# Reordering one engine's k sum against the modulation rows, and waiting earlier for the routing constants

## The diff under test

In the prologue of GpSimd's program `add_k(t)` moves behind `rest_of_mod` of the same tile; before, it stood ahead of it. The order around it was: power of tile t+1, k sum of t, low parts of t, power of t+2. It is: power of tile t+1, low parts of t, k sum of t, power of t+2. This holds for the k sums of tiles 1, 2 and 3; that of tile 4 comes behind the power of tile 6. Apart from it, VectorE and TensorE wait for the routing constants ahead of step 0 and no longer inside step 1.

```diff
@@ gpsimd
                     add_k(0, True)
                     inverse_std(2)
-                    add_k(1, False)
                     for e in range(B):
                         rest_of_mod(B + e, e)
                     with pool.Fori(2, GA + 1) as t:
+                        add_k(t - 1, False)
                         inverse_std(t + 1)
-                        add_k(t, False)
                         for e in range(B):
                             rest_of_mod(B * t + e, e)
                     inverse_std(GA + 2)
-                    add_k(GA + 1, False)
+                    for t in (GA, GA + 1):
+                        add_k(t, False)
@@ vector
+            dve.wait_ge(route_consts, ROUTE_CONSTS)
             for i in range(TG - 1):
-                if i == 1:
-                    dve.wait_ge(route_consts, ROUTE_CONSTS)
                 step(i)
@@ tensor, step
                 transpose_qz(i + 1)
-                if i == 1:
-                    pe.wait_ge(route_consts, ROUTE_CONSTS)
@@ tensor
             pe.wait_ge(router_in, 16)
+            pe.wait_ge(route_consts, ROUTE_CONSTS)
             for i in range(TG - 1):
                 step(i)
```

## What the kernel has to compute

```python
mod = silu(c) @ wmod                       # 6 rows of 512 for each batch entry: sa ca ga sb cb gb
h = layernorm(x) * (1 + ca) + sa
q = elu(h @ Wq.T) + 1;  k = elu(h @ Wk.T) + 1;  v = h @ Wv.T      # 16 heads of 32
kv = einsum('bhtd,bhte->bhde', k, v)
z = 1 / (einsum('bhtd,bhd->bht', q, k.sum(tokens)) + 1e-6)
x = x + ga * (einsum('bhtd,bhde,bht->bhte', q, kv, z) @ Wo.T)
h = layernorm(x) * (1 + cb) + sb
x = x + gb * top2_of_8_experts(h)          # each expert: x @ Wa[e] @ Wb[e], rank 128
```

## Where the time went without the edit

| | |
|---|---|
| time, median of 3 | 428.79 us (428.5 to 429.08) |
| the profiled execution | 429.08 us, span 427.2 us |
| granted TensorE clock, mean | 0.995 |
| TensorE busy | 406.7 us, 95% |
| VectorE busy | 342.9 us, 80% |
| GpSimd busy | 186.9 us, 44% |
| ScalarE busy | 162.1 us, 38% |
| share of the chain that ended last | TensorE 56%, VectorE 26%, issue 8%, ScalarE 4%, DMA 4%, GpSimd 1% |

### One profiled run, no edit

One profiled execution on the slowest core, in us unless ns is written; L12 is line 12 of the kernel. 1 busy time (PEld: TensorE's weight loads), 2 busy tenths in 40 slices (PEclk: granted clock), 3 DMA queues, 4 the chain that ended last, 5 costly groups with the idle time before them and its releaser, 6 DMA issues.

```text
span 427.2 us, 6912 instructions
## 1 busy us (share of the span) xinstructions
PE 406.7 (95%) x2131; PEld 326.0 (76%) x2131; DVE 342.9 (80%) x738; ACT 162.1 (38%) x338; POOL 186.9 (44%) x225
## 2 busy tenths in 40 slices
PE   5999999999999999999999899889999999999996
PEld 2578888886878888888777678668878888886886
DVE  6779999989888999999999896867637637638796
ACT  1836666534323432332433322223443443442201
POOL 0055555223553754674661523162465474452211
PEclk9999999999999999999999999989999999999999
DMA  7999800242041032111232935124244245133934
GB/s 274 389 387 395 327 0 12 87 198 98 17 150 46 26 49 28 31 44 25 39 55 57 395 29 195 29 76 145 56 141 151 62 145 173 46 123 86 379 131 146
DMA packets 27091, 55.99 MB, mean 131 GB/s; under 512 B 6638, under 2 KB 7022, under 8 KB 26289
## 3 DMA queue, kind: packets, MB, share of 16 engines
q1 hardware_dynamic: 21712, 43.21, 30.5%
q0 software_dynamic: 4192, 10.26, 7.9%
q10 hardware_dynamic: 1152, 2.10, 1.3%
HBM read 40.70 MB, written 16.70 MB: 134 GB/s over the span
## 4 chain that ended last, share of the span: by engine, by line
PE 56%; DVE 26%; issue 8%; ACT 4%; DMA 4%; POOL 1%; ACTq 0%; SPq 0%; DVEq 0%; POOLq 0%
PE bank L1536 18%; PE bank L1714 4%; DMA x_blk<-h_rows,meta_blk 3%; PE bank L1755 3%; PE bank L1756 3%; PE bank L1782 3%; PE bank L1791 2%; PE bank L1792 2%; PE bank L1705 2%; PE bank L1797 2%; PE bank L1515 2%; DVE bn L1024 2%; PE bank L1521 2%; PE bank L1599 2%; DVE den L1165 1%
## 5 line engine op out<-in xcount | busy, mean ns | idle before, releaser
L1536 PE MATMUL bank<-w_hi,hT_hi 128*128 128x512 f32 x188 | 55.2, 415 | 0.0
L1536 PE MATMUL bank<-w_lo,hT_hi 128*128 128x512 f32 x188 | 50.7, 391 | 0.1
L1536 PE MATMUL bank<-w_hi,hT_lo 128*128 128x512 f32 x188 | 50.5, 390 | 0.0
L539 POOL TENSOR_SCALAR var_eps<-mean_var 128x1 f32<-128x1 f32 x24 | 14.6, 607 | 76.2 <-DVE mean_var L1027 75.8
L1536 PEld LDWEIGHTS bank<-w_lo,hT_hi 128*128 128x128 f32 x188 | 35.2, 188 | 8.4 <-DVE w_lo L1052 0.5
L1536 PEld LDWEIGHTS bank<-w_hi,hT_lo 128*128 128x128 f32 x188 | 35.2, 188 | 7.9 <-DVE hT_lo L1048 0.3
L637 POOL DMA_INDIRECT parts<-y_blk,meta_blk x23 | 24.0, 1043 | 39.0 <-DVE y_blk L1287 35.3
L560 POOL TENSOR_TENSOR k_acc<-k_acc,k_sb 128x512 f32<-128x512 f32 x14 | 24.7, 1764 | 30.9 <-DVE k_sb L1077 30.9
L1536 PEld LDWEIGHTS bank<-w_hi,hT_hi 128*128 128x128 f32 x188 | 32.8, 189 | 6.4 <-issue 1.4
L1043 DVE SCALAR_TENSOR_TENSOR h<-h,rstd,mods 128x512 f32<-128x512 f32 x24 | 23.6, 982 | 8.8 <-POOL rstd L541 8.4
L629 POOL DMA_INDIRECT x_blk<-h_rows,meta_blk x23 | 23.5, 1024 | 14.1 <-DMA meta_blk<-slots 8.6
(11 more groups left out here) (231 smaller groups left out, 1014.4 us busy)
## 6 DMA issues: line engine op xcount, KB each, us to landing
xq<-x SPq DMA_DIRECT2D x18, 256.0 KB, 4.1
wmod_raw<-wmod SPq DMA_DIRECT2D x4, 1024.0 KB, 15.1
part<-parts SPq DMA_DIRECT2D x16, 256.0 KB, 5.6
out<-xq SPq DMA_DIRECT2D x15, 256.0 KB, 2.4
wmod_raw<-wmod SPq DMA_DIRECT2D x4, 512.0 KB, 5.3
wo_f<-wo SPq DMA_DIRECT2D x2, 1024.0 KB, 11.0
wa_raw<-wa SPq DMA_DIRECT2D x1, 2048.0 KB, 17.3
wb_raw<-wb SPq DMA_DIRECT2D x1, 2048.0 KB, 20.0
```

Of the source, the lines that this page charges most:

```text
L1536: last = mm(dst, part[:, cols(k)], w_of(k), start=(part is hi and w_of is w_hi_of and k == 0), stop=(part is passes[2][0] and w_of is pass ...
```

## Timing with the edit

The edit cost 0.6% of the run time.

The changed kernel took 431.69 us (median of 6, 429.91 to 432.38) against 428.65 us before on the same chips: a ratio of 1.006, 95% interval 1.0045 to 1.0077, or about 3.0 us slower. The kernel before was traced in one of its longer executions (429.08 us, span 427.2 us), so the shift is read at the same instruction of two traces and not from the spans.

What follows compares the result with a forecast made beforehand. TensorE and an equally tight loop through VectorE, ScalarE and GpSimd bound prologue tiles 1 to 4; 428.8 + 2.6 (k sums) + 0.2 (earlier wait) = 431.6 us, taken as 431.3 for a possibly shorter k sum, range 429.8 to 432.5.

Steps and rivals of the forecast that it cites:

- The main cause: Prologue tiles: the k sum, 1.74 us, put between low parts and next tile's power, makes TensorE wait for h.
- the k sums' own delay: Prologue: about 0.9 us at each of three powers (tiles 3, 4, 5) behind a moved sum, +2.6 us.
- the spare time of h: Tiles 1 to 4: h is done at 64.69 us, TensorE transposes it at 65.36, so 0.67 us to spare.
- a small gain: One modulation sum per tile loses its stretch (0.74 to 1.79 us); only 0.2 us counted, as the high part awaits ScalarE.
- 1.74 - 0.67 - 0.2: Each TensorE wait: k sum less spare time of h less the counted gain, about 0.9 us.
- The fourth k sum: Prologue: it delays only phi_k of tile 5, by about 1 us, where TensorE has room.
- TensorE's early wait: Ahead of step 0: constants done at 115.05 us, TensorE starts at 114.22; stall 0.9 us, counted as 0.2 us.
- VectorE's early wait: Ahead of step 0: VectorE gets there later than 115.05 us, when the constants are done, and pays nothing.
- The way to the other side: Prologue: freed 1.05 us per tile passes ScalarE whole, k sum costs little; 428.0 us; chances: faster 0.04, within 0.2% 0.07.

## Looking back

### Why the prediction was right, and which of its terms were mis-sized

The forecast was 431.3 us, in a range of 429.8 to 432.5, and the change took 431.69 us (428.65 before on the same chips), so +3.0 us where +2.5 was forecast. The direction and the main cause were right. That the size came so near is partly luck: the k sums' own delay was forecast at 2.6 us and is 1.8 us, and two effects that the forecast didn't have, a stretch at half clock and an overlap of VectorE and GpSimd, made up for it.

**The main cause.** GpSimd's k sum, 1.7 us long, was moved from a stretch in which GpSimd idled to the place between the low parts of the modulation rows and the power that the next tile's h waits for. That is a closed loop through VectorE, ScalarE, GpSimd and TensorE, as tight as TensorE's own work. With that move alone the kernel took 430.32 us against 428.27 for the kernel before, measured beside it, and TensorE, which had no gap there before, waited 0.50 to 0.54 us for h in each of three tiles. With the k sum one place further, behind the power, those waits were gone and the time was 429.39 us against the same 428.27. The forecast said just this mechanism.

**Its size.** I forecast 0.9 us for each of three tiles, 2.6 us in all. The traces show 0.5 us per tile (the tile took 11.23 us and not 10.73) and 1.8 us at the end of the prologue. The step that failed is the sum for each tile, the k sum less the spare time of h less a small gain, "1.74 - 0.67 - 0.2": it added the whole k sum to the path. The k sum did take 1.75 us there, but the power behind it then ran in 0.57 us and not 0.92, at a time when VectorE stood waiting and no longer ran beside it, so rstd came only 1.34 us later behind the low parts. The spare time of h gave 0.61 us of it and the nearer start of the low parts 0.24; 1.34 - 0.61 - 0.24 is the measured 0.5 us. That the six modulation sums would become 1.05 us shorter and gain little by it was right: they took 4.06 us and no longer 5.1, and 0.24 us came of it where 0.2 was counted.

**The fourth k sum**, that of tile 4, was forecast to delay only VectorE's k_sb of tile 5. It delayed h as well: it started 0.13 us ahead of VectorE's second operation on h, which took 1.71 us and not 0.75, and TensorE waited 0.16 us.

**TensorE's early wait** for the routing constants was forecast as a stall of 0.9 us (the two times it was taken from, 115.05 and 114.22 us, give 0.83) with a cost of 0.2 us. TensorE stalled 0.74 us and got all of it back within the step; with the waits moved alone the kernel took 428.53 us against 428.27, which can't be told from nothing.

**VectorE's early wait** was forecast to "pay nothing" since the constants are ready by then. This step failed. The wait, though satisfied, made VectorE's next operation start 0.07 us later: in the three traces with it the operation begins 0.10 us behind the end of ScalarE's relu_q that it needs, in four without it 0.03 us. That operation, phi_q of tile 8 (xq from exp_q and relu_q), began 0.05 to 0.09 us ahead of a GpSimd subtraction (wa_lo) that has two SBUF inputs, as it has; with the wait it is a toss-up. In one trace of the changed kernel it came first by 0.02 us and took 0.69 us, in the other second by 0.02 us and took 1.82 us, and TensorE was 1.0 us later from there. With the waits moved and the k sums left alone it came first by 0.01 us. The kernel before, with three waits on VectorE that wait for nothing, took 429.51 us against 428.58, its phi_q 1.82 us long. So the overlap costs some 0.9 us where it happens. How often it happens in the changed kernel isn't known from two traces: with VectorE's wait alone put back the kernel took 430.71 us against 428.58, +2.1 us, where the whole change was at +3.0 in one measurement and +4.0 in another. The page "SBUF — State Buffer" of the Trainium skill, section "Who interferes with whom", says that a VectorE instruction with two SBUF inputs and a GpSimd instruction that reads SBUF contend, and adds: "Issue order, not op shape, decides who blocks." The traces here agree, with 0.69 us for phi_q where it started first and 1.82 us where it started second.

**What was not foreseen.** In some executions the granted clock fell to 1.2 GHz for 3.4 us between 241 and 247 us of the span. Between the two traces of the changed kernel this cost 1.0 us (1.36 us late ahead of it, 2.33 us behind it). The executions with it have a mean granted clock of 0.992: 13 of 19 of the changed kernel and 4 of 33 of the kernel before; with the k sums moved in any way 22 of 38, with them in their old place 7 of 53. So a part of the 3.0 us is this stretch, which comes oftener in it than in the kernel before. What decides it is open: TensorE sat idle as long just ahead of it in an execution without it (0.97 us) as in one with it (0.98 us). Also, the shift against the kernel before shrank from 1.7 to about 1 us at 311 us in the shorter trace of the changed kernel, where TensorE in the kernel before had waited 0.51 us for a gather of expert rows. That this is more than the chance of one execution wasn't tried.

**The way to the other side** (the sums' freed time passing through ScalarE whole, 428.0 us) didn't come: ScalarE's copy of the high parts still stood behind its copies of hT, and started without a wait as soon as they were done, so the low parts began only 0.24 us earlier in the tile.

### What to carry to other kernels

Before an operation is moved on an engine that is mostly idle, ask which of its places are idle and what stands right behind the new one: 1.7 us were free while GpSimd waited and cost 0.5 us a tile in front of an operation that others waited for. Then look at what runs on VectorE at that moment: of two overlapping operations with two float32 inputs each, one on VectorE and one on GpSimd, the one that started second was stretched in these traces. Even the move that freed the path (the k sum behind the power) made VectorE's operation on h 0.96 us longer in each tile by starting 0.13 us ahead of it, and the kernel stayed 1.1 us slower than before, of which the overlap in the prologue made 0.75 us. Where two such starts lie within 0.1 us, waits that wait for nothing can cost 0.9 us, as they did with phi_q, so one trace of such a kernel isn't enough. And when executions of one kernel differ, compare those with the same granted clock: here one stretch at 1.2 GHz was worth 1.0 us.

### What the runs showed of the hardware

- Two-input float32 operations of 128x512 on VectorE and GpSimd: the one that started second was stretched. VectorE 0.01 to 0.13 us behind: 1.82 us for 0.69 (phi_q) and 1.71 for 0.75 (the second operation on h), while GpSimd took 1.28 to 1.30 us. VectorE first: 0.69 us, unchanged, and GpSimd took 1.75 to 1.83 us. A difference of 0.02 us in the starts was enough.
- Both can be stretched in turn: where the k sum started beside a running VectorE operation, it took 1.75 us, and the VectorE operation that began 0.5 us behind it took 1.78 us for 0.74.
- The power on 128x1, GpSimd's too, took 0.92 us beside VectorE's two-input operation on h and 0.57 us where VectorE waited.
- One satisfied wait on VectorE moved the next operation by 0.07 us, three by 0.10.
- A stretch of 3.4 us at 1.2 GHz cost 1.0 us; matmuls of 512 columns took 0.63 us in it and not 0.39.
